# A graph layer with a mixture-of-experts block: first layer norm in six unequal blocks, edge arrays loaded later, transposes of finished tiles placed earlier

**Trace summary.** One profiled execution on the slowest core, in us unless ns is written; L12 is line 12 of the kernel. 1 busy time (PEld: TensorE's weight loads), 2 busy tenths in 40 slices (PEclk: granted clock), 3 DMA queues, 4 the chain that ended last, 5 costly groups with the idle time before them and its releaser, 6 DMA issues.

```text
span 845.9 us, 14495 instructions
## 1 busy us (share of the span) xinstructions
PE 741.3 (88%) x4571; PEld 679.5 (80%) x4571; DVE 525.2 (62%) x1185; ACT 437.8 (52%) x916; POOL 542.8 (64%) x533
## 2 busy tenths in 40 slices
PE   1037998998999999899899989989999599999992
PEld 1036887997998899799799989979997399999992
DVE  3567665665665666666566666656651457788872
ACT  3426556556556555555555665565550365544450
POOL 3377777777777777777677777777710046565652
PEclk9999998999999999999999999999999699999997
DMA  7672333333333333333233323333315100000000
GB/s 223 198 238 82 100 97 98 94 100 98 97 96 98 94 96 99 99 96 94 88 98 97 94 84 99 98 96 94 95 32 199 48 5 14 25 25 25 12 25 29
DMA packets 38591, 75.64 MB, mean 89 GB/s; under 512 B 7886, under 2 KB 22750, under 8 KB 38522
## 3 DMA queue, kind: packets, MB, share of 16 engines
q0 software_dynamic: 19968, 54.55, 22.1%
q1 hardware_dynamic: 18042, 19.41, 7.1%
q10 hardware_dynamic: 512, 0.85, 0.3%
HBM read 68.30 MB, written 6.48 MB: 88 GB/s over the span
## 4 chain that ended last, share of the span: by engine, by line
PE 67%; DVE 8%; issue 7%; POOL 5%; ACT 5%; ACTq 4%; DMA 3%; DVEq 1%; SPq 0%; POOLq 0%
PE ps L1177 33%; PE ps L1160 17%; PE ps L1121 6%; PE ps L1122 5%; PE ps L1123 5%; POOL gath L426 4%; DVE lo L826 3%; ACTq L580 1%; ACTq L575 1%; DMA gath<-xn_d,idx_col 1%; ACT hi L569 1%; ACT ring L582 1%; DVE stat L715 1%; DMA src_rows<-in_src_dram 1%; DVE ps L836 1%
## 5 line engine op out<-in xcount | busy, mean ns | idle before, releaser
L426 POOL DMA_INDIRECT gath<-xn_d,idx_col x416 | 439.0, 1055 | 147.4 <-issue 127.6
L1177 PE MATMUL ps<-w,ring 128*128 128x256 f32 (+1 forms) x1600 | 376.7, 386 | 14.4 <-ACT ring L582 14.4
L1177 PEld LDWEIGHTS ps<-w,ring 128*128 128x128 f32 (+1 forms) x1600 | 296.7, 191 | 57.7 <-ACT ring L582 16.5
L826 DVE SCALAR_TENSOR_TENSOR lo<-gath,norm_col,hi 128x256 fp32r<-128x256 f32 x416 | 185.0, 481 | 135.1 <-ACT hi L569 135.1
L1160 PE MATMUL ps<-sel,hi 128*128 128x272 f32 x832 | 197.9, 319 | 40.7 <-DVE lo L826 40.5
L582 ACT ACTIVATE ring<-ps 128x896 f32 (+1 forms) x139 | 129.8, 934 | 184.1 <-DVE ps L836 183.8
L569 ACT ACTIVATE hi<-gath,norm_col 128x256 fp32r<-128x256 f32 x416 | 181.3, 502 | 20.2 <-DMA gath<-xn_d,idx_col 20.1
L1160 PEld LDWEIGHTS ps<-sel,hi 128*128 128x128 f32 x832 | 139.2, 193 | 51.8 <-issue 44.8
L1160 PE MATMUL ps<-sel,lo 128*128 128x272 f32 x832 | 175.1, 292 | 0.0
L820 DVE TENSOR_TENSOR sel<-iota,key_win 128x816 fp32r<-128x816 f32 (+1 forms) x139 | 139.1, 1001 | 0.3 <-issue 0.2
L1160 PEld LDWEIGHTS ps<-sel,lo 128*128 128x128 f32 x832 | 133.2, 192 | 0.0
(11 more groups left out here) (154 smaller groups left out, 564.8 us busy)
## 6 DMA issues: line engine op xcount, KB each, us to landing
gath<-xn_d,idx_col POOLq DMA_INDIRECT x416, 2.8
w<-in_L_gnn_weight_dram SPq DMA_DIRECT2D x16, 256.0 KB, 5.5
w_all<-in_L_ffn_W_dram SPq DMA_DIRECT2D x8, 512.0 KB, 6.8
xn_d<-xn SPq DMA_DIRECT2D x5, 640.0 KB, 3.3
out_dram<-o SPq DMA_DIRECT2D x12, 256.0 KB, 2.1
x<-in_x_dram SPq DMA_DIRECT2D x4, 640.0 KB, 10.4
w_raw<-in_L_ffn_W_dram SPq DMA_DIRECT2D x2, 512.0 KB, 4.2
x<-in_x_dram SPq DMA_DIRECT2D x1, 512.0 KB
```

The costliest lines, as they stand in the source:

```text
L426: nc.gpsimd.indirect_dma_start(out=gath[:, slot, :], out_offset=None, in_=xn_d, in_offset=bass.IndirectOffsetOnAxis(ap=idx_flat[:, j:j + 1 ...
L826: V.scalar_tensor_tensor(out=lo[:, j % (2 * GT), :], in0=gath[:, j % (4 * GT), :], scalar=norm_flat[:, j:j + 1], in1=hi[:, j % (2 * GT), : ...
L1177: done = mm(bank[4 + t % 2][0:n, 0:D], agg[:, h, r, col:col + n], w[:, r, h, :], start=k == 0, stop=k == UNITS - 1)
```

**Starting point.**

| | before |
|---|---|
| time, median of 3 (lowest to highest) | 844.69 us (844.11 to 846.37) |
| the profiled execution's own time | 847.73 us |
| its span | 845.9 us |
| mean granted TensorE clock | 0.971 |
| first gather (GpSimd) starts | 39.41 us |
| last sums of the edge groups, then the rest of `transform` from | 634.45 us |
| mean of the kept tiles, ahead of the routing | 667.05 us |
| busy: TensorE / VectorE / ScalarE / GpSimd | 88% / 62% / 52% / 64% |

**Computes.**

```python
def _layernorm(x, axis=-1, eps=1e-05):
    m = jnp.mean(x, axis=axis, keepdims=True)
    v = jnp.var(x, axis=axis, keepdims=True)
    return (x - m) / jnp.sqrt(v + eps)

# x: 3125 nodes x 256; 53125 edges with src, dst (sorted), rel_type of 16, norm
def _L0_gnn_ref(h, weight, norm, src, dst, rel_type):
    transformed = jnp.einsum('ni,rio->rno', h, weight)
    msg = transformed[rel_type, src] * norm
    return jax.ops.segment_sum(msg, dst, num_segments=h.shape[0])

x = x + _L0_gnn_ref(_layernorm(x, axis=-1), L0_gnn_weight, edge_weight1, src, dst, edge_type_16)
# the ffn: routing by the mean over all nodes, the top 2 of 8 experts, exact gelu, layer norm
x = x + _L0_ffn_ref(_layernorm(x, axis=-1)[None], ...)[0]
```

**Change tried.** LN1 has six blocks of 3, 5, 6, 5, 4 and 2 tiles. VectorE takes the moments of a block before it computes the biases of the block before. The source rows are still loaded at the start, now as one set after their memsets; destination, relation and norm rows are issued only when the second block of x has landed. ScalarE's copies of the transposed columns stand elsewhere among the blocks. `places` comes after the selection of group 0, and ScalarE waits for it after splitting group 0. At the end, the transposes of a finished tile stand behind the next tile's `transform` instead of behind all of them.

```diff
-XBLOCKS = ((0, 5), (5, 10), (10, 15), (15, 20), (20, NT))
+XBLOCKS = ((0, 3), (3, 8), (8, 14), (14, 19), (19, 23), (23, NT))
...
-            for rows, src, here in ((src_rows, src_in, src_here), (dst_rows, dst_in, dst_here),
-                                    (rel_rows, rel_in, rel_here),
-                                    (norm_rows, norm_in.rearrange("e one -> (e one)"), norm_here)):
+
+            def load_rows(rows, src, here):
                 nc.scalar.dma_start(rows[0:cut, :], flat(src[0:cut * CHUNK])).then_inc(here, 16)
-            act.wait_ge(rows_filled, 4)
-            for rows, src, here in ((src_rows, src_in, src_here), (dst_rows, dst_in, dst_here),
-                                    (rel_rows, rel_in, rel_here),
-                                    (norm_rows, norm_in.rearrange("e one -> (e one)"), norm_here)):
                 nc.scalar.dma_start(rows[cut:end, :], flat(src[cut * CHUNK:end * CHUNK])).then_inc(here, 16)
                 nc.scalar.dma_start(rows[end:NCH, 0:TAIL], src[end * CHUNK:N_EDGES].unsqueeze(0)).then_inc(here, 16)
+            act.wait_ge(rows_filled, 4)
+            load_rows(src_rows, src_in, src_here)
+            act.wait_ge(x_in_sem[1], 16)
+            load_rows(dst_rows, dst_in, dst_here)
+            load_rows(rel_rows, rel_in, rel_here)
+            load_rows(norm_rows, norm_in.rearrange("e one -> (e one)"), norm_here)
...
+            ln1_block(0)
             act.wait_ge(meta_tp, 1)
             nc.scalar.activation(idx_col[:], tile_cols(0), ACT.Copy).then_inc(idx_ready_sem, 1)
-            ln1_block(0)
+            ln1_block(1)
+            ln1_block(2)
+            ln1_block(3)
             act.wait_ge(meta_tp, 3)
             nc.scalar.activation(rel_col[:], tile_cols(2), ACT.Copy).then_inc(meta_copied, 1)
-            ln1_block(1)
+            ln1_block(4)
+            ln1_block(5)
             act.wait_ge(meta_tp, 4)
             nc.scalar.activation(norm_col[:], tile_cols(3), ACT.Copy).then_inc(meta_copied, 1)
-            for b in range(2, len(XBLOCKS)):
-                ln1_block(b)
...
-            act.wait_ge(places_ready, 1)
             for gr in range(NGR):
                 split_hi(gr)
+                if gr == 0:
+                    act.wait_ge(places_ready, 1)
...
+            stats(0)
+            stats(1)
+            biases(0)
             dve.wait_ge(src_here, 48)
             V.tensor_copy(srcf_rows[:], src_rows[:]).then_inc(floats_ready, 1)
-            stats(0)
+            stats(2)
+            biases(1)
+            stats(3)
+            biases(2)
             dve.wait_ge(dst_here, 48)
             V.tensor_copy(dstf_rows[:], dst_rows[:]).then_inc(floats_ready, 1)
             dve.wait_ge(rel_here, 48)
             V.tensor_copy(relf_rows[:], rel_rows[:]).then_inc(floats_ready, 1)
-            biases(0)
-            stats(1)
-            biases(1)
-            stats(2)
-            biases(2)
+            stats(4)
+            biases(3)
+            stats(5)
+            biases(4)
             dve.wait_ge(meta_tp, 2)
             V.tensor_copy(dst_col[:], tile_cols(1)).then_inc(dst_ready, 1)
-            stats(3)
-            biases(3)
-            stats(4)
-            biases(4)
+            biases(5)
...
-            places()
-
...
                 choose(gr)
+                if gr == 0:
+                    places()
...
             for t in range(NT):
                 if DONE_AT[t] == NGR:
                     transform((max(PLAN[NGR][0], t * UNITS), (t + 1) * UNITS))
-            for t in range(NT):
-                if DONE_AT[t] + 4 >= NGR:
-                    xl_tile(t)
+                if t > 0 and DONE_AT[t - 1] + 4 >= NGR:
+                    xl_tile(t - 1)
+            xl_tile(NT - 1)
```

More of the change, by code:

```diff
@@ L142, in gnn_ffn @@
         ones = sb("ones", [P, P])
-        minus_half = sb("minus_half", [P, 5])
-        eps = sb("eps", [P, 5])
+        minus_half = sb("minus_half", [P, 6])
+        eps = sb("eps", [P, 6])
         gamma = sb("gamma", [P, D])
```

**After the run.** Change in run time: -1.6%.

| | before | after |
|---|---|---|
| time, median of 4 runs (lowest to highest) | 844.67 us (844.11 to 846.37) | 831.52 us (830.5 to 833.62) |
| the profiled execution's own time, and its span | 847.73 us, 845.9 us | 833.62 us, 831.8 us |
| LN1's last normalisation ends (ScalarE) | 34.56 us | 24.47 us |
| first gather starts (GpSimd) | 39.41 us | 28.43 us |
| from there to the issue of the ffn weights behind the last edge sums | 595.23 us | 595.56 us |

The ratio is 0.9844, 95% interval 0.982 to 0.9868: 13.15 us faster by the medians. The two profiled executions are 14.1 us apart, and the last four rows of the table split these: 11.0 us at the start, 2.3 us at the end of the graph stage, 1.2 us in the ffn, less 0.3 us that the long stage between took more.

What follows compares the result with a forecast made beforehand. The prediction took a serial loop, not an engine, to bound the kernel until the first gather. It summed 844.7 - 9 (start) - 2 (end of graph stage) to about 833.8 us, range 830.5 to 838.5.

Steps and rivals of the forecast that it cites:

- What bound the start: Before the first gather: a serial loop, 3.9 us a round with VectorE working 2.3; first gather 9 us earlier when changed.
- ScalarE as the next limit: LN1, from block 1's biases at about 14.3: 22 tiles at 0.51 us and a 0.5 us copy end at about 26.
- The cast of the source rows kept at 10.9 us: VectorE at the start: cast stays at 10.9, two blocks run before it, block 1's biases come at about 14.3.
- The last store: Between LN1 and the first gather: two tiles instead of five, perhaps 1 us shorter; first gather at about 30.
- Everything behind the first gather shifts as a whole: Gathers, weight loads and matmuls hang on the last store; 3.6 us of moved place arithmetic fit the first gather's wait.
- The end of the graph stage: Tile 22's transposes and tile 23's normalisation run beside the last transform: about 2 us less.
- The slower way: Late destination and relation arrays stall VectorE before block 4, first gather falls behind 39.4: 848 us; slower given 0.03.

Runs made afterwards that it cites:

- the overlap alone: Changed kernel with the source rows cast before any moments, moments still one block ahead of the biases: 834.66 us, ratio 0.9862.

**Why the prediction was right in the main, and where it was short.**

Predicted were 833.8 us (the sum as written, 844.7 - 9 - 2, gives 833.7), from 830.5 to 838.5; measured were 831.52. The steps:

- **What bound the start.** I said that a serial loop bound it: moments, power, biases, then the next block. That holds. With the old order of VectorE put back in full (source rows cast first, biases behind their own moments) the first gather starts at 36.04 us instead of 28.43. These 7.6 of the 11.0 us at the start are the main cause of the result. By the median times it is less, but clear of the intervals: that kernel is 7.7 us faster than the kernel before, the changed one 13.15, so the two orders together are worth 5.45 us. With the early start alone (VectorE's moments before the source rows land, but the serial loop) it starts at 30.39, with the overlap alone at 30.84. So each alone is worth 5.65 and 5.20 us, and both together only 7.61, because behind VectorE stands ScalarE, whose 25 normalisations and two copies run from 10.60 to 24.47 us with 0.49 us of idle time. (In the run with the overlap alone the source rows landed 0.64 us earlier than in the one with neither, 8.83 against 9.47; an estimate from these for equal landings is 4.6 us, not 5.20.) With the old order and the edge arrays early as well, the first gather starts at 37.45; before the change at 39.41. So loading them later is worth 1.4 us on top of the old order, all through the source rows, though the median times do not show it. With the new order it is worth 2.6 us: loaded early, they also hold up the third block of x, for which VectorE then stands 1.32 us. The 1.96 us that are left were not tried apart; 1.75 of them lie between the last normalisation and the first gather, where the last store is two tiles instead of five.
- **ScalarE as the next limit.** Right, from the second block's biases on, which still hang on the cast of the source rows, as I had said. I let ScalarE end at about 26, it ended at 24.47.
- **The cast of the source rows kept at 10.9 us.** This step failed. It stood at 9.99: with the other three edge arrays issued later, the source rows land earlier, though they are themselves issued later (2.66 instead of 1.00 us). In the four profiles with the edge arrays late in which VectorE waited for the source rows, they were there at 8.83 to 9.99 us; with all arrays issued at the start, in three profiles, at 10.87 to 11.20. I had read the change in loading as a risk alone; it was a gain. It gave 0.9 of the 1.3 us by which the biases of the second block came sooner, at 13.04 and not 14.3; the other 0.4 us are moments that took less than I allowed, and ScalarE's work took another 0.3 us less. So the first gather came at 28.43, not at about 30, and as I had rounded 39.41 less 30 down to 9, the start gave 11.0 us instead of 9. That is most of the 2.3 us by which the sum was short.
- **The last store.** I took 1 us off for two tiles instead of five. From the last normalisation to the first gather it takes 3.96 us instead of 4.85: right.
- **Everything behind the first gather shifts as a whole.** From the first gather to the issue of the ffn weights it takes 595.23 us before and 595.56 after. The place arithmetic moved behind the first selection cost nothing: it was over at 27.65 us, and VectorE's first split came at 35.30.
- **The end of the graph stage.** About 2 us were predicted from moving the transposes of tile 22, and with them tile 23's normalisation, beside the last transform. That holds: with the transposes of all three tiles put back behind the last transform, and nothing else, the last tile's messages again come 2.34 us after the first of them, and the end of the stage takes 32.41 instead of 30.15 us, 2.26 us more.
- **The slower way**, destination and relation rows so late that VectorE stands, did not come: the destination rows are cast at 15.48 us with no wait ahead. What VectorE can stand for is x, which I had not reckoned with: in the run with only the transposes put back, whose start is the changed kernel's own, the fourth block of x came at 13.84 us, and the first gather started at 29.08.
- **Not in the sum**: the ffn took 1.2 us less in the profile. It goes with TensorE's clock, told below, and with no part of the change that I can point to.

**What to carry to other kernels.**

Where two engines hand small results to and fro, put one engine's next block ahead of its answer to the last, and then look for the engine that is the limit next: here ScalarE, which made two fixes that are worth 5.65 and 5.20 us alone worth only 7.6 together. An experiment that undoes one of two such parts shows too little (2.0 and 2.4 us); undo both before you call either a side matter. And once an engine starts as soon as its data lands, whatever is loaded beside that data comes onto the path, so load late what is needed late.

**What the runs showed of the hardware that was not expected.**

TensorE's granted clock falls in some places in one run and not in another, and this scatters the time by as much as a small part of the change. A granted clock of 1.00 is 2.4 GHz, 0.50 is 1.2 GHz. In the ffn's start TensorE waits once for ScalarE's first gelu. In the changed kernel (windows: from and to, us, busy us and instructions, granted clock, DMA share, GB/s; then the wait):

```profile
668.14:672.14 4.00, 3.09 (x22) 1.00 0.02 4
672.14:676.14 4.00, 4.00 (x36) 1.00 0.00 0
```

```profile
PE ps L1129 <- ACT g L683: 0.9, 1, 0.9
```

and in the kernel with all transposes at the end:

```profile
669.86:673.86 4.00, 2.38 (x11) 0.85 0.01 4
673.86:677.86 4.00, 4.00 (x27) 0.73 0.00 0
```

```profile
PE ps L1129 <- ACT g L683: 1.6, 1, 1.6
```

The wait ends 16.6 to 16.7 us after the mean in both. In the second, TensorE had come back from 1.2 to 2.4 GHz about 10 us after the mean, not 11.6 as in the changed kernel, in the midst of the ffn's first matmuls; it got to the wait earlier, stood 1.6 us instead of 0.9, and the clock then fell to 1.2 GHz again. From the mean to the end it took 178.64 us there and 178.85 us in the kernel before the change, which also waits 1.5 us and falls, against 177.6 to 177.8 in the kernels with a wait of 0.7 to 0.9 us and no fall. It is not tied to the transposes: the kernel with both orders undone and the edge arrays early has them in their new place, and it waited 1.7 us, fell, and took 178.7 us. So this 1.1 us cannot be credited to the change.

The long stage of edge groups scatters more: from the first gather to the issue of the ffn weights the profiles took 590.7 to 595.6 us, with no relation that I can see to what the kernels changed. The shortest belongs to the kernel with both orders undone and the edge arrays early. Its granted clock over the whole stage is that of the others (0.98, against 0.97 to 0.98), but it fell elsewhere: in the first 30 us after the first gather it was 0.83, where the kernel before the change and the changed kernel had 1.00, and little was lost there, as 60 matmuls ran against 61 in both. In the 40 us that begin 60 us after the first gather it was 1.00, where the kernel before the change had 0.91 and the changed kernel 0.96, and in the last stretch 1.00 against 0.98. What makes the clock fall there was not tried. Beside a change of 13 us this is small; for parts of 1 to 2 us the positions in the trace decide, and the times alone do not.
